# Expert loop of a mixture-of-experts kernel: rows gathered three experts ahead, and a one-hot matrix in pairs of token tiles

## The diff under test

The gathered rows get four buffers in place of two, and the table, the row numbers and the gather run three experts ahead of the products in place of two. A gather now needs the buffer of four experts before it. In a turn of the loop, VectorE makes the row numbers before the low part of the transposed rows, not behind it. The one-hot matrix is laid out as 8 pairs of token tiles: the columns that a matmul loads as its weights stand 4 bytes apart, in place of 32. The comparison writes the same 128 x 2048 bf16 elements, with a constant operand of 128 x 2 that is broadcast over the 8 pairs, and places that are broadcast over the 128 columns.

```diff
-        GROUP, RING = 8, 4
+        GROUP, RING, AHEAD = 8, 4, 3
...
-        slots = sb("slots", [P, P, TILES], BF16)
+        slots = sb("slots", [P, P, 2], BF16)
...
-        pick = sb("pick_e", [P, 2, P, TILES], BF16)
+        pick = sb("pick_e", [P, 2, TILES // 2, P, 2], BF16)
...
-        xg = sb("xg", [P, 2, HALVES, DIM])
+        xg = sb("xg", [P, RING, HALVES, DIM])
...
-        s_gat = [sem(f"e_gat{j}") for j in range(2)]
+        s_gat = [sem(f"e_gat{j}") for j in range(RING)]
...
             def gather(i, q, ahead):
-                e, k = i * GROUP + q + ahead, (q + ahead) % 2
+                e, k = i * GROUP + q + ahead, (q + ahead) % RING
                 pool.wait_ge(s["rows_made"], e + 1)
-                need(pool, s["xt_full"], e * 2 - 2)
+                need(pool, s["xt_full"], (e - RING + 1) * 2)
...
-                    if not ends(i, q, 2):
-                        gather(i, q, 2)
-                    if not ends(i, q, 3):
-                        fetch_vals(i, q, 3)
+                    if not ends(i, q, AHEAD):
+                        gather(i, q, AHEAD)
+                    if not ends(i, q, AHEAD + 1):
+                        fetch_vals(i, q, AHEAD + 1)
...
-                    mm = pe.matmul(ps_tab[:, 0:HALVES * VCOLS], pick[:, k, :, t], vals[:, k, t, :], start=(t == 0),
+                    mm = pe.matmul(ps_tab[:, 0:HALVES * VCOLS], pick[:, k, t // 2, :, t % 2], vals[:, k, t, :], start=(t == 0),
...
-                    if not ends(i, q, 2):
-                        tabulate(i, q, 2)
+                    if not ends(i, q, AHEAD):
+                        tabulate(i, q, AHEAD)
...
-                mine = r["place"][:, bass.ds(e, 1), :].broadcast_to([P, P, TILES])
-                dve.tensor_tensor(pick[:, k, :, :], slots[:, :, :], mine, ALU.is_equal).then_inc(s["pick_made"], 1)
+                whole = [P, TILES // 2, P, 2]
+                mine = r["place"][:, bass.ds(e, 1), :].rearrange("p o (a b) -> p (o a) b", b=2).unsqueeze(2)
+                dve.tensor_tensor(pick[:, k, :, :, :], slots[:, :, :].unsqueeze(1).broadcast_to(whole),
+                                  mine.broadcast_to(whole), ALU.is_equal).then_inc(s["pick_made"], 1)
...
+                    if not ends(i, q, AHEAD):
+                        tell(i, q, AHEAD)
                     if not ends(i, q, 1):
                         low_part_x(i, q, 1)
-                    if not ends(i, q, 2):
-                        tell(i, q, 2)
...
-                    if not ends(i, q, 3):
-                        make_pick(i, q, 3)
+                    if not ends(i, q, AHEAD + 1):
+                        make_pick(i, q, AHEAD + 1)
```

More of the change, by code:

```diff
@@ L1441, in _ @@
         def _(pool):
-            pool.iota(slots[:, :, :], pattern=[[1, P], [0, TILES]], base=0, channel_multiplier=0,
+            pool.iota(slots[:, :, :], pattern=[[1, P], [0, 2]], base=0, channel_multiplier=0,
                       allow_small_or_imprecise_dtypes=True).then_inc(s["const"], 1)
@@ L1490, in _ @@
             fetch_vals(0, 0, 0)
[L1491 to L1494, removed]
+            for n in range(AHEAD):
+                fetch_vals(0, n + 1, 0)
+                gather(0, n, 0)
             for w in LOW_ON_POOL:
@@ L1527, in turn @@
             def turn(i, q, ahead):
-                e, k = i * GROUP + q + ahead, (q + ahead) % 2
-                pe.wait_ge(s_gat[k], turns(2, i, q, ahead) * 32)
+                e, k = i * GROUP + q + ahead, (q + ahead) % RING
+                pe.wait_ge(s_gat[k], turns(RING, i, q, ahead) * 32)
                 need(pe, s["x_lo"], e)
@@ L1563, in down @@
                     mm.then_inc(s["y_full"], 1)
-            tabulate(0, 0, 0)
-            tabulate(0, 1, 0)
+            for n in range(AHEAD):
+                tabulate(0, n, 0)
             turn(0, 0, 0)
@@ L1670, in _ @@
             make_pick(0, 0, 0)
[L1671 to L1674, removed]
+            for n in range(AHEAD):
+                make_pick(0, n + 1, 0)
+                tell(0, n, 0)
             for w in "gu":
```

## The program it belongs to

```python
probs = jax.nn.softmax(logits.astype(jnp.float32), axis=-1)
top_w, top_i = jax.lax.top_k(probs, K)
...
pos = jnp.sum(jnp.cumsum(onehot, axis=0) * onehot, axis=-1) - 1
valid = pos < C
loc = flat_e * C + jnp.minimum(pos, C - 1)
...
xg = jnp.zeros((E * C + 1, d), dtype=x.dtype).at[safe_loc].set(x2[tok])[:E * C]
xg = xg.reshape(E, C, d)
h = jax.nn.silu(jnp.einsum('ecd,edf->ecf', xg, w_gate)) * jnp.einsum('ecd,edf->ecf', xg, w_up)
y = jnp.einsum('ecf,efd->ecd', h, w_down).reshape(E * C, d)
y_tok = y[loc] * flat_w[:, None]
out = jnp.zeros((T, d), dtype=x.dtype).at[tok].add(y_tok)
```

## The kernel as it stood

| | |
|---|---|
| time, median of 3 runs | 3112.74 us (3108.22 to 3125.87) |
| the profiled execution: time, span | 3135.82 us, 3134.1 us |
| busy share of the span: TensorE / VectorE / ScalarE / GpSimd | 84% / 76% / 35% / 56% |
| first and last start of a transpose of gathered rows | 2336.5 us, 3104.0 us |
| share of the chain that ended last in the gather's DMA | 10% |

### Its profile

How to read it: one execution, slowest core, us unless ns; L and a number is a source line. 1 busy time by engine, 2 the same in 40 slices (tenths; PEclk the granted TensorE clock), 3 DMA queues, 4 the chain that set the end, 5 groups by cost and what they waited for, 6 DMA issues and landing times. The chain is left out here.

```text
span 3134.1 us, 39863 instructions
## 1 busy us (share of the span) xinstructions
PE 2642.8 (84%) x12312; PEld 1947.9 (62%) x12312; DVE 2392.6 (76%) x3613; ACT 1093.7 (35%) x1963; POOL 1748.5 (56%) x1049
## 2 busy tenths in 40 slices
PE   4888888888888888888888789999658899898997
PEld 2455555555555555555555478787558888888886
DVE  3499998999899999999999835666556666666664
ACT  2322232222222222222323233333134445454554
POOL 0267665756565666566556644344146666666665
PEclk8999998988898889888988989999778989899998
DMA  8310000000000110001000030110157777777785
GB/s 250 143 34 14 24 30 34 13 21 33 34 13 21 33 33 13 21 33 33 10 24 33 11 139 1 41 40 30 38 198 203 202 200 202 200 203 202 206 219 111
DMA packets 100835, 262.00 MB, mean 84 GB/s; under 512 B 11104, under 2 KB 19680, under 8 KB 100320
## 3 DMA queue, kind: packets, MB, share of 16 engines
q1 hardware_dynamic: 61024, 173.31, 15.8%
q0 software_dynamic: 28672, 67.13, 11.0%
q10 hardware_dynamic: 11008, 20.19, 1.9%
HBM read 193.21 MB, written 67.37 MB: 83 GB/s over the span
## 5 line engine op out<-in xcount | busy, mean ns | idle before, releaser
L478 POOL TENSOR_TENSOR wsum<-wsum,pick 128x1056 f32<-128x1056 f32 x240 | 638.2, 2659 | 70.5 <-DVE pick L808 53.6
L808 DVE TENSOR_SCALAR pick<-idx,g_lut 128x1056 f32<-128x1056 int32 x256 | 450.5, 1760 | 0.0
L536 ACT ACTIVATE attn<-ps_s,nmax 128x512 f32<-128x512 f32 x256 | 174.8, 685 | 741.4 <-DVE nmax L758 741.4
L462 POOL TENSOR_TENSOR qrot<-prod 128x512 f32<-128x512 f32 x128 | 162.4, 1291 | 354.9 <-DVE prod L742 354.9
L1467 POOL DMA_INDIRECT xg<-via_xn,rows x128 | 202.6, 1583 | 266.6 <-DVE rows L1652 238.5
L115 PE MATMUL ps_s<-kvT,qp 128*128 128x512 f32 x256 | 134.1, 524 | 248.8 <-ACT attn L536 208.1
L115 PEld LDWEIGHTS ps_s<-kvT,qp 128*128 128x128 f32 x256 | 56.6, 221 | 355.3 <-ACT attn L536 258.7
L1478 POOL DMA_INDIRECT out<-y_e,rows x128 | 219.5, 1715 | 52.5 <-issue 39.1
L1665 DVE TENSOR_TENSOR xgT<-ps_xg,xgT 128x512 fp32r<-128x512 f32 x128 | 84.9, 689 | 204.2 <-ACT xgT L1588 204.2
L612 PE MATMUL ps_q<-xT,wq 128*128 128x512 f32 x512 | 232.1, 596 | 8.7 <-DMA wq<-in_wq 8.7
L674 PE MATMUL ps_t<-attnT,kv 128*128 128x512 f32 x512 | 230.3, 592 | 0.8 <-ACT attnT L545 0.8
(11 more groups left out here) (224 smaller groups left out, 7591.4 us busy)
## 6 DMA issues: line engine op xcount, KB each, us to landing
raw_g<-in_w_gate SPq DMA_DIRECT2D x64, 512.0 KB, 5.1
raw_u<-in_w_up SPq DMA_DIRECT2D x64, 512.0 KB, 6.4
raw_d<-in_w_down SPq DMA_DIRECT2D x64, 512.0 KB, 3.6
idx<-in_idx SPq DMA_DIRECT2D x16, 528.0 KB, 3.6
via_lutw<-wsum ACTq DMA_DIRECT2D x16, 528.0 KB, 2.8
lw<-via_lutw SPq DMA_DIRECT2D x11, 768.0 KB, 11.9
fold<-in_woT ACTq DMA_DIRECT2D x4, 1024.0 KB, 21.3
x_sb<-in_x SPq DMA_DIRECT2D x4, 1024.0 KB, 18.3
```

The source lines that it names most:

```text
L478: pool.tensor_tensor(wsum[:, :], wsum[:, :], pick[:, k % PICKS, :], ALU.add)\
L536: act.activation(attn[:, b % 2, j, :], ps_s[j % 2][:, :], ACT.Exp, bias=nmax[:, b % 2, j:j + 1], accum_out=esum[:, b % 2, j:j + 1]).then_i ...
L808: dve.tensor_scalar(pick[:, k % PICKS, :], idx[:, :], float(k), g["lut"][:, k:k + 1], ALU.is_equal, ALU.mult).then_inc(s["picked"], 1)
```

## On the chip

Run time went down by 5.7%.

| | before | after |
|---|---|---|
| median | 3110.48 us (4 runs) | 2941.30 us (4 runs) |
| ratio, 95% interval | | 0.9429 (0.9345 to 0.9513) |
| profiled execution, span | 3134.1 us | 2905.9 us |
| first transpose of gathered rows starts | 2300.3 us | 2257.3 us |
| from there to the end of the span | 833.8 us | 648.6 us |

The change saved 169 us in the medians. It took 185 us out of the loop in the profiled pair; the other 43 us by which those two spans differ lie ahead of the loop, in stages that the change doesn't touch, where the granted clock differs from execution to execution (0.90 and 0.94 here between 150 and 1100 us; over the whole span, from 0.915 to 0.941 in six executions of the changed kernel).

The account below looks back on a forecast made before the run. The prediction took TensorE to set the expert loop's pace, with one wait of weight, for gathered rows. Gains of 80 + 15 + 5, less 2 and 15, made 83 us, so 3030 us, between 2985 and 3080.

Parts of the forecast that it names:

- The wait for the gathered rows: Expert loop, TensorE's transposes: waits of 82.7 us in all, nearly all removed by gathering one expert further ahead, about 80 us.
- The clock: TensorE's mean grant of 0.92: with fewer pauses, half speed less often, put at 15 us as an estimate.
- one slow matmul (0.63 us): A down matmul just behind a late transpose, quoted with the mean grant of 0.92 beside the 15 us clock gain.
- The table: Its 16 matmuls take 1.17 us; columns 4 bytes apart may save up to 10 us or nothing; 5 in the sum.
- What comes next: DMA engines' busy share from 0.75 to 0.84, GpSimd filled nearly 10 us a turn; 15 us taken back for new waits.
- The 2 us for the third table and gather ahead of the loop: Ahead of the expert loop, the third table and gather were to cost 2 us.
- The picture behind the sum: Expert loop: TensorE sets the pace and has one wait of weight, 82.7 us; the next largest is 3.6 us.
- The length of a turn: Expert loop: a turn takes about 12.2 us, by the first and last transposes.
- The comparison: On VectorE: should keep its 1.22 us; even doubled, VectorE, busy for 65% of the time, would have room.
- the prediction's slower case: DMA engines give no more, the wait moves, the comparison doubles onto the path, 1 us a turn: about 3175 us; slower 0.05.

## Review

### Why the direction was right and the size wrong

The prediction was 3030 us, with a range of 2985 to 3080; measured were 2941 us, a gain of 169 us in place of 83. The main cause of the gain is that a latency ring was opened: before, the row numbers of the next gather were made on VectorE behind the low part of the rows that the gather before it had brought, so that a turn of the loop lasted as long as one whole trip from gather to gather (12.76 us). Exchanging these two steps on VectorE alone, with two buffers, two experts ahead and the old layout, brought the turn to 10.40 us and the kernel to 0.951 of its time; gathering three ahead with four buffers alone brought 10.54 us and 0.952. All parts together: 9.81 us and 0.943.

A turn lost 2.95 us (12.76 - 9.81), and the runs split it into three terms. In the kernel before TensorE was idle for 10.45 of 100 us between 2400 and 2900 us, that is 1.33 us of a turn. Its work took the other 11.43 us; with the order alone exchanged, at full clock and without a pause, the same work took 10.40, so that 1.03 us were half speed. With all parts a turn takes 9.81 us, 0.59 less; the table's share of the chain of waits fell from 9.8% of 10.40 us to 4.1% of 9.81 us, which is 0.62 us, so this term is the layout's and not the further buffers'. In 63 turns the three are 84, 65 and 37 us, 186 together; the loop of the profiled pair was shorter by 185. The 169 us are of whole launches, which vary: from 2907.7 to 2951.0 us in six executions of the changed kernel.

- **The wait for the gathered rows.** The prediction took 80 us for its end and said that one expert further ahead would remove nearly all of it. The size is right: TensorE's idle time was 84 us, of which 79 us were waits for the gather behind the first, and one wait of 4.1 us is left, the first. Gathering further ahead does remove it; that the exchange on VectorE would do so alone was not foreseen.
- **The clock.** The prediction took 15 us for fewer stretches at half speed; full speed gave 65. This is the largest miss. The step that failed was the size of this term: it was put beside one slow matmul (0.63 us) and not worked out from the granted clock, though the prediction quoted that as 0.92. A clock of 0.92 over 64 turns of 12.2 us is 62 us lost, less what fell into the pauses. Read as a mix of full and half speed, a clock of 0.91 is half speed for 18% of the time, 2.3 us of a turn of 12.76, and half of that, again less what fell into the pauses, is what full speed gives back. That pauses lower the clock was shown by putting one of 1.7 us into each turn of the changed kernel: the clock fell from 1.00 to 0.90 and the turn grew by 2.83 us, 1.15 more than the pause. A pause of 0.8 us left the clock at 1.00 and cost 0.91 us in a turn, about as much as eight unused transposes in its place, 0.89 us. The Trainium skill (TensorE: Matmul & The Clock Gate, section "Loop structure matters more than you think") says that a loop with a long wait for a DMA between its matmuls lets TensorE's clock fall to half, and that matmuls which follow at once keep it up. The trace agrees in the direction, 0.91 with the waits in the loop and 1.00 without them; but the waits here were 1.26 us a turn in the mean, and pauses of 0.79 us left the clock at full speed.
- **The table.** The prediction gave the layout a few tenths of a microsecond in a turn at most and put 5 us into the sum; it gave 0.59 us, 37 us. At full clock the 16 weight loads, whose mean is 162 ns with columns 32 bytes apart, take 97 ns with 4 bytes, and TensorE sets the pace once the wait is gone. The Trainium skill (SBUF — State Buffer, section "Door 1: The DMA port swizzle") says that reads which stay in one 16-byte line run at full bandwidth and that each step to a new line pays; the two means go the way it says, with four columns to a line after and one before.
- **What comes next.** The prediction took back 15 us for new waits on the DMA engines and GpSimd. There were none on TensorE: between 2400 and 2800 us it is busy for all of the time, and the DMA engines moved 268 GB/s at a busy share of 0.96 to 0.98, where they had moved 205 at 0.75. This share was no sign of a limit at 0.75, though 0.97 leaves little. GpSimd was said to be filled for nearly 10 us of a turn; its busy time was 64 of 100 us before, 7.8 us of a turn of 12.2, and is 73 of 100 us after, 7.2 us of 9.81. The 2 us for the third table and gather ahead of the loop are not to be seen either: from the last VectorE instruction of the stage ahead to the first transposes it took 17.2 us before and 15.0 us after.
- **The picture behind the sum.** The prediction said that TensorE set the pace and had one wait. The sum of its waits and work does come out, but it doesn't say what a part is worth. With the new layout alone the table was shorter by 0.6 us and the turn no shorter (12.84 us against 12.76): the wait for the gather grew by as much. The chain of waits, with 50.7% in the gather's DMA and no product in it between 2590 and 2640 us, shows the ring; the prediction did not follow it.
- **The length of a turn.** The prediction took it as 12.2 us, from a first transpose in a stretch that began at 2330 us. In the whole trace the first starts at 2300.3 us, and a turn is 12.76.

Two lesser points held. The comparison kept its time with the new layout alone, 1220 ns against 1219; in the changed kernel its mean is 1.34 us, as it was with the order alone, on no path that counts. The fears behind the prediction's slower case, a limit at the DMA engines' present rate and a comparison of twice the time, both stayed out.

Open: whether the two further buffers add anything once order and layout are changed (with the order alone and the old layout TensorE was already busy for all of the time), and what ends the longer issue of a gather. Its median is 1.73 us before, 1.01 us with the order alone, 1.80 us with the depth alone and 1.01 us after, so that it goes with the order.

### What to carry to other kernels

Before adding up an engine's waits and work, follow the chain of waits through one whole turn of a loop: where it leads from a step to the same step one turn later, only what is on that ring shortens the turn, and an exchange of two instructions on one queue may open it as well as more buffers do. Once it is open, work that had been hidden in the wait (here the layout's 37 us) counts in full. A granted clock under 1 in a stretch with pauses is a term of its own: price it by the share of the time at half speed, and not by one slow matmul.

### What was not expected of the hardware

Pauses of 0.79 us in each turn left TensorE's clock at 1.00, and pauses of 1.66 us brought half speed behind about three of four of them, with down matmuls at 0.63 us in place of 0.39. In the kernel before, waits of 1.50 and 2.19 us were also followed by transposes at full speed (1.09 us), and some of 1.04 us by slow ones (1.86 us), so the length of the one pause doesn't settle it alone.
